# Expert outputs summed into two arrays of rows, even and odd, joined before attention

## What was changed

There is a second array `sum_odd` in DRAM, set to zero in the routing stage by eight stores. Experts with even numbers add into `sum_d`, those with odd numbers into `sum_odd`, and GpSimd's wait for the expert before is gone. At the end SyncE loads `sum_d` into `x_sb` once expert 14 has landed, and `sum_odd` into `lat` after expert 15. VectorE adds batches 0 to 3, GpSimd 4 to 7. VectorE's adds stand ahead of its `full_batches` section, GpSimd's ahead of its own.

```diff
@@ -967,6 +967,7 @@
         pathf_ok, px_ok, x_ok, var_ok, st_ok, xn_ok = (sem(n) for n in ("pathf_ok", "px_ok", "x_ok", "var_c", "st_c", "xn_ok"))
         pt_ok, xnT_ok, pl_ok, sub_ok, exp_ok, cs_ok = (sem(n) for n in ("pt_ok", "xnT_ok", "pl_ok", "sub_ok", "exp_ok", "cs_ok"))
         NCONST = 10
+        zero_rows, zero_set = sb("zero_rows", [S, D]), sem("zero_set")
         cs0, hot_ok, rank_ok = (sem(n) for n in ("cs0", "hot_ok", "rank_ok"))
         block = ctx.enter_context(nc.Block())
 
@@ -981,16 +982,20 @@
                              res["path"][b, 0:P * (CT - 1), ST - S:ST].rearrange("(t p) j -> p t j", p=P)).then_inc(path_in[b], 16)
                 sp.dma_start(pathb[0:CR[-1], b * CT + CT - 1, :], res["path"][b, P * (CT - 1):C, ST - S:ST]).then_inc(path_in[b], 16)
             load_rows(sp, io, res, B - 1)
+            sp.wait_ge(zero_set, 1)
+            for b in range(B):
+                sp.dma_start(res["sum_odd"][b * S:(b + 1) * S, :], zero_rows[:, :]).then_inc(kept_rows, 16)
             sp.dma_start(res["W_first"], io["W1"][0].rearrange("(k p) h -> p k h", p=P)).then_inc(res["w1_in"][0], 16)
             sp.dma_start(res["W_second"], io["W2"][0].rearrange("(j p) d -> p j d", p=P)).then_inc(res["w2_in"][0], 16)
             for b in range(B):
                 sp.wait_ge(xn_ok, b + 1)
                 sp.dma_start(res["sum_d"][b * S:(b + 1) * S, :], x_sb[:, b, :]).then_inc(kept_rows, 16)
                 sp.dma_start(res["xn_d"][b * S:(b + 1) * S, :], xn[:, b, :]).then_inc(kept_rows, 16)
-            sp.wait_ge(kept_rows, 32 * B)
+            sp.wait_ge(kept_rows, 48 * B)
 
         @block.gpsimd
         def _(pool):
+            pool.memset(zero_rows[:, :], 0.0).then_inc(zero_set, 1)
             pool.iota(iota_e[:, :], pattern=[[1, E_N]], base=0, channel_multiplier=0,
                       allow_small_or_imprecise_dtypes=True).then_inc(cs_ok, 1)
             pool.memset(before[:, :], 0.0).then_inc(cs0, 1)
@@ -1013,7 +1018,7 @@
             pool.memset(res["gidx"][:, NT:NTB], 0).then_inc(cs_ok, 1)
 
             pool.wait_ge(idx_ok, 1)
-            pool.wait_ge(kept_rows, 32 * B)
+            pool.wait_ge(kept_rows, 48 * B)
             for i, to in enumerate((res["xg_sb"][:, 0, 0:DQ], res["xg_sb"][:, 1, 0:DQ], res["xg_sb"][:, 0, DQ:D])):
                 pool.indirect_dma_start(out=to, out_offset=None, in_=half_rows(res["xn_d"]),
                                         in_offset=bass.IndirectOffsetOnAxis(ap=res["gidx"][:, i:i + 1], axis=0)).then_inc(res["xg_in"][i], 16)
@@ -1255,7 +1260,7 @@
     xt_mm, xt_ok, t_mm, y_mm, py_rd, y_ok = (sem(n) for n in ("xt_mm", "xt_okd", "t_mm_e", "y_mm", "py_rd", "y_ok"))
     last_out, more_out, zeros = sem("last_out"), sem("more_out"), sem("zeros_e")
     from_ok = sem("from_ok")
-    took = sem("took_e")
+    took, added = sem("took_e"), res["added"]
     first_chunk = res["table"]
 
     def chunks_of(eng, e):
@@ -1304,12 +1309,13 @@
         sp.dma_start(res["Wq"], io["Wq"].rearrange("(k p) n -> p k n", p=P)).then_inc(res["wq_in"], 16)
         sp.dma_start(res["Wo"], io["Wout"].rearrange("(k p) n -> p k n", p=P)).then_inc(res["wo_in"], 16)
 
-        more = sp.value_load(first_chunk[0:1, 2 * E_N + 1:2 * E_N + 2], min_val=E_N, max_val=CHUNKS - E_N)
-        sp.wait_ge(last_out, 16 * E_N + 16)
-        sp.wait_ge(more_out, 16 * more + 16)
-        sp.sem_inc(took, 1)
-        for b in range(B):
-            sp.dma_start(x_sb[:, b, :], res["sum_d"][b * S:(b + 1) * S, :]).then_inc(x_back[b], 16)
+        for n, into, sums in ((E_N - 1, x_sb, res["sum_d"]), (E_N, res["lat"], res["sum_odd"])):
+            more = sp.value_load(first_chunk[0:1, E_N + 1 + n:E_N + 2 + n], min_val=n, max_val=CHUNKS - E_N)
+            sp.wait_ge(last_out, 16 * n + 16)
+            sp.wait_ge(more_out, 16 * more + 16)
+            sp.sem_inc(took, 1)
+            for b in range(B):
+                sp.dma_start(into[:, b, :], sums[b * S:(b + 1) * S, :]).then_inc(x_back[b], 16)
 
     def expert_pe(pe):
         def first_layer(c, w, part):
@@ -1468,10 +1474,10 @@
             pool.indirect_dma_start(out=ahead, out_offset=None, in_=half_rows(res["xn_d"]),
                                     in_offset=bass.IndirectOffsetOnAxis(ap=from_row[:, 0:1], axis=0)).then_inc(xg_in[2], 16)
 
-        def scatter(c, y, to_row, y_out):
+        def scatter(c, sums, y, to_row, y_out):
             pool.wait_ge(y_ok, c)
             pool.sem_inc(took, 1)
-            pool.indirect_dma_start(out=half_rows(res["sum_d"]), out_offset=bass.IndirectOffsetOnAxis(ap=to_row[:, 0:1], axis=0),
+            pool.indirect_dma_start(out=half_rows(sums), out_offset=bass.IndirectOffsetOnAxis(ap=to_row[:, 0:1], axis=0),
                                     in_=y, in_offset=None, compute_op=ALU.add).then_inc(y_out, 16)
 
         for y in (y_more, y_last):
@@ -1482,14 +1488,15 @@
         with pool.Fori(0, E_N - 1, 2) as e:
             for u in range(2):
                 m0, m1 = earlier_more(pool, e + u)
+                sums = (res["sum_d"], res["sum_odd"])[u]
                 with pool.Fori(m0 + 1, m1 + 1) as m:
                     gather(m + e + u)
-                    pool.wait_ge(last_out, 16 * e + 16 * u + 16)
-                    pool.wait_ge(more_out, 16 * m0 + 16)
-                    pool.sem_inc(took, 1)
-                    scatter(m + e + u, y_more, to_more, more_out)
+                    scatter(m + e + u, sums, y_more, to_more, more_out)
                 gather(m1 + e + u + 1)
-                scatter(m1 + e + u + 1, y_last, to_last, last_out)
+                scatter(m1 + e + u + 1, sums, y_last, to_last, last_out)
+        for b in range(B // 2, B):
+            pool.wait_ge(x_back[b], 32)
+            pool.tensor_tensor(x_sb[:, b, :], x_sb[:, b, :], res["lat"][:, b, :], ALU.add).then_inc(added, 1)
 
     return last_out, expert_sp, expert_pe, expert_act, expert_pool, expert_dve
 
@@ -1909,7 +1916,8 @@
 
             def variances(m):
                 for b in (2 * m, 2 * m + 1):
-                    dve.wait_ge(x_back[b], 16)
+                    if b == B // 2:
+                        dve.wait_ge(res["added"], B // 2)
                     ins = dve.bn_stats(stats[:, b, :], x_sb[:, b, :])
                 link(ins)
                 for b in (2 * m, 2 * m + 1):
@@ -1937,6 +1945,10 @@
             expert_dve(dve)
             dve.wait_ge(res["vec_in"], 48)
             link(dve.scalar_tensor_tensor(qk_scale[:, :], gammas[:, 0:1], -DH ** -0.5, gammas[:, 1:2], ALU.mult, ALU.mult))
+            for b in range(B // 2):
+                dve.wait_ge(x_back[b], 32)
+                dve.tensor_tensor(x_sb[:, b, :], x_sb[:, b, :], lat[:, b, :], ALU.add).then_inc(res["both_in"], 1)
+            dve.wait_ge(res["both_in"], B // 2)
             full_dve(dve)
             for m in range(B // 2 + 1):
                 if m < B // 2:
@@ -2196,8 +2208,7 @@
                 dve.wait_ge(s_did, per * r + count[0])
                 dve.sem_inc(took, 1)
 
-            for x_in in res["x_back"]:
-                dve.wait_ge(x_in, 16)
+            dve.wait_ge(res["added"], B // 2)
             dve.wait_ge(d_in, 48 * r + 48)
             dve.tensor_copy(rows[0:S, CT, :], x_sb[:, bass.ds(b, 1), :].rearrange("p o d -> p (o d)"))
             dve.drain()
@@ -2650,7 +2661,7 @@
         res["wi_in"], res["head_sub"], res["head_exp"] = sem("wi_in"), sem("head_sub"), sem("head_exp")
         res["wkv_in"], res["wq_in"], res["wo_in"], res["vec_in"] = sem("wkv_att"), sem("wq_att"), sem("wo_att"), sem("vec_in")
         res["x_back"] = [sem(f"x_back{b}") for b in range(B)]
-        res["c_in"] = sem("c_in")
+        res["c_in"], res["added"], res["both_in"] = sem("c_in"), sem("added"), sem("both_in")
         res["rows_in"] = [sem(f"rows_in{b}") for b in range(B)]
         res["path_in"] = [sem(f"path_in{b}") for b in range(B)]
         res["p_out"] = [sem(f"p_out{b}") for b in range(B)]
@@ -2711,6 +2722,7 @@
     sc = {"dist": nc.dram_tensor("dist", (8, CP, ST), FP32, kind="Internal").ap(),
           "xn_d": nc.dram_tensor("xn_d", (XT, D), FP32, kind="Internal").ap(),
           "sum_d": nc.dram_tensor("sum_d", (XT + P, D), FP32, kind="Internal").ap(),
+          "sum_odd": nc.dram_tensor("sum_odd", (XT + P, D), FP32, kind="Internal").ap(),
           "k_d": nc.dram_tensor("k_d", (8, P, D), FP32, kind="Internal").ap(),
           "v_d": nc.dram_tensor("v_d", (8, P, D), FP32, kind="Internal").ap(),
           "path": nc.dram_tensor("path", (8, CP, ST), BF16, kind="Internal").ap()}
```

## The program it belongs to

```python
x = x + _L0_xattn_ref(ctx_1024, _layernorm(x))          # path alignment
x = x + _L0_ffn_ref(_layernorm(x), ...)                 # 16 experts, 3 of them for each row
x = x + _L1_xattn_ref(ctx_1024, _layernorm(x), mask, ...)
x = x + _L1_ffn_ref(_layernorm(x), ...)

# _L0_ffn_ref
hidden = relu(einsum('btd,edh->bteh', x, W1) + b1)
expert_out = einsum('bteh,ehd->bted', hidden, W2) + b2
return einsum('bte,bted->btd', gate_topk, expert_out)
```

## Where the time went without the edit

| what | before |
|---|---|
| time, median of 3 (lowest, highest) | 1165.15 us (1162.83, 1170.13) |
| profiled execution: its time, its span | 1162.24 us, 1160.5 us |
| TensorE busy over the span | 1031.1 us (89%) |
| VectorE, ScalarE, GpSimd busy | 523.6, 346.2, 267.4 us |
| granted clock 744.5 to 750.2, 750.2 to 754.0, 754.0 to 758.4 | 0.86, 0.50, 0.84 |
| scatter-adds, each on GpSimd, and to landing (median) | 45, 1.59 us, 4.1 us |
| GpSimd idle until `sum_d<-att,to_last` had landed | 76.4 us in 15 waits |
| two chunks without a gap: scatter-adds start at | 511.06 and 518.91 us |
| a scaled output ready (L1442), the chunk of the second group below | 500.92 + 0.36 us |
| VectorE add of 100x512 into x (L1154), median | 688 ns |

### One profiled run, no edit

The page is one execution under the profiler, slowest core; times in us unless marked ns, Lnnn a source line. Parts: engine busy times, 40 slices in busy tenths (PEclk is TensorE's granted clock), DMA queues, the critical chain, the costliest instruction groups (busy, mean ns, idle before and its releaser), DMA issues. The chain is left out here.

```text
span 1160.5 us, 19539 instructions
## 1 busy us (share of the span) xinstructions
PE 1031.1 (89%) x6297; PEld 638.0 (55%) x6298; DVE 523.6 (45%) x2008; ACT 346.2 (30%) x900; POOL 267.4 (23%) x371
## 2 busy tenths in 40 slices
PE   8966679936968999999999999799999989999997
PEld 8952235523455566565665665565456655555553
DVE  7848888883672222222222222266855543212212
ACT  4625766761121122222222222153254410000000
POOL 1862211220012223233332323300030001111111
PEclk9989899967988899999999999999999989999999
DMA  8966005127515485767777754660030014000000
GB/s 324 249 154 227 1 0 190 56 102 177 196 43 186 140 255 142 250 210 241 236 240 242 212 179 116 189 181 1 1 146 1 2 19 145 1 0 1 19 10 28
DMA packets 74653, 148.29 MB, mean 128 GB/s; under 512 B 12930, under 2 KB 24970, under 8 KB 73758
## 3 DMA queue, kind: packets, MB, share of 16 engines
q1 hardware_dynamic: 63750, 129.11, 33.3%
q0 software_dynamic: 9520, 14.56, 6.1%
q10 hardware_dynamic: 1320, 3.84, 1.3%
HBM read 128.16 MB, written 19.33 MB: 127 GB/s over the span
## 5 line engine op out<-in xcount | busy, mean ns | idle before, releaser
L2600 DVE SCALAR_TENSOR_TENSOR tiles<-bf,shared 128x400 f32<-128x400 f32 x64 | 32.4, 567 | 129.9 <-PE bf L2519 129.6
L2534 PE MATMUL acc<-tiles 128*128 128x400 f32 x256 | 90.7, 506 | 0.0
L1320 PE MATMUL ba<-shared,att 128*64 128x256 f32 x736 | 90.2, 388 | 0.0
L1343 PE MATMUL ba<-shared,att 128*64 128x256 f32 x736 | 83.4, 379 | 0.9 <-ACT att L1416 0.9
L1320 PE MATMUL ba<-Wmem,att 128*64 128x256 f32 x672 | 82.4, 388 | 1.0 <-ACT att L1397 0.5
L1343 PE MATMUL ba<-Wmem,att 128*64 128x256 f32 x704 | 81.1, 384 | 0.0
L1437 DVE TENSOR_TENSOR att<-ba,att 128x256 f32<-128x256 f32 x45 | 19.1, 425 | 136.1 <-PE ba L1343 136.1
L1474 POOL DMA_INDIRECT sum_d<-att,to_more x29 | 46.3, 1595 | 143.2 <-DMA sum_d<-att,to_last 76.4
L2493 PE MATMUL bf<-shared,Wmem 128*128 128x400 f32 x192 | 71.8, 511 | 2.3 <-PEq L53 1.6
L1432 DVE TENSOR_SCALAR att<-ba,b 128x64 f32<-128x64 f32 x180 | 39.2, 278 | 72.2 <-PE ba L1334 71.9
L1401 ACT COPY xg_sb<-xg_sb 128x256 f32<-128x256 f32 x46 | 18.6, 405 | 175.1 <-DMA xg_sb<-xn_d,from_row 175.1
(11 more groups left out here) (412 smaller groups left out, 1959.0 us busy)
## 6 DMA issues: line engine op xcount, KB each, us to landing
Wmem<-in_W SPq DMA_DIRECT2D x16, 2048.0 KB, 9.4
shared<-in_W SPq DMA_DIRECT2D x16, 2048.0 KB, 8.3
cT<-in_ctxT SPq DMA_DIRECT2D x8, 1444.0 KB, 15.0
ctx_rows<-in_ctx SPq DMA_DIRECT2D x8, 1280.0 KB
Wmem<-in_Wkv SPq DMA_DIRECT2D x2, 2048.0 KB, 8.6
tiles<-in_WoT SPq DMA_DIRECT2D x4, 1024.0 KB, 13.6
Wmem<-in_WiT SPq DMA_DIRECT2D x3, 1024.0 KB, 6.8
cost_mem<-dist SPq DMA_DIRECT2D x8, 330.6 KB, 5.1
```

Source lines behind the costliest of these rows:

```text
L1320: ins = pe.matmul(pa[part][h * Q:(h + 1) * Q, :], xT[:, k, :], w[:, k, h * HH + part * DQ:h * HH + (part + 1) * DQ], start=k == 0, stop=k ...
L1343: ins = pe.matmul(py[h * Q:(h + 1) * Q, :], hT[:, j, :], w[:, j, h * DQ:(h + 1) * DQ], start=j == 0, stop=j == HJ - 1)
L2534: ins = pe.matmul(acc[k][:, 0:NT4], WoT[:, f, k * P:(k + 1) * P], hs[i % 4][:, :], start=f == 0, stop=f == FJ - 1)
L2600: dve.scalar_tensor_tensor((h1[i % 4], h2[i % 2])[k][:, :], bank[i % NBK][:, 0:NT4], 0.0, wb[k][:, g * NT4:(g + 1) * NT4], ALU.max, ALU.mu ...
```

## Forecast, written ahead of the run

TensorE was taken to bound the expert stage with nearly gapless matmuls. From 1165.2 us, the handover adds 10.6 and the experts give back 0.5: 1175.3 us, predicted as 1175, range 1167 to 1180.

## On the chip

Run time went up by 0.9%.

The changed kernel takes 1177.07 us (median of 4 runs, 1166.71 to 1183.02), the kernel before in the same runs 1163.99 us (1160.95 to 1170.13). The ratio is 1.009, 95% interval 1.0047 to 1.0133: about 1% slower, a small change, but one whose interval excludes 1. (The ratio is an estimate of its own; the quotient of the two medians is 1.011.) The profiled execution of it was its fastest, 1166.71 us with a span of 1165.0 us; that of before had a span of 1160.5 us.

A forecast was written before the change was run, and what follows sets the result against it.

The forecast's parts named there:

- The late start of TensorE: Handover to attention: VectorE's wait for the second array, four adds and control code delay TensorE's warming matmuls by 10.6 us.
- No gain from the dropped wait: Expert stage: dropping GpSimd's wait leaves the late gathers late, as they were issued ahead of it; only 0.5 us back.
- the two reasons given: Expert stage: the gather TensorE lacked was late because it flew beside the scatter-add and a 2 MB weight load.
- The 0.5 us that the sum gave back: Expert stage: gain credited for scatter-adds issued earlier without GpSimd's wait, subtracted from the forecast time.
- a second cause: Expert stage: the scatter-add in flight, besides the 2 MB weight load, makes the gather late; no size of its own.
- The zero stores: Ahead of the first gather: 1.6 MB of stores fall into slack, with no time added.
- The early load of x: Last expert: the earlier load of x falls into idle queues, with no time added.
- the late signal: Handover: VectorE passes the full-batch section, whose end all engines wait for, only after its adds; TensorE starts 10.6 us later.

## Afterwards

### Why the prediction was right, and where its reasons fell short

**The main cause.** The kernel became slower because the attention stage now starts later, and dropping GpSimd's wait for the scatter-adds of the expert before gave nothing back. From the last scatter-add to the attention stage's first projection the changed kernel takes 32.9 us, where it took 21.9 us before: 11.0 us more, for loading and adding the second array there. With the handover changed alone (old wait kept, all experts into one array that is joined with x at the end) the kernel took 1174.48 us against 1162.58 us before, ratio 1.012. With the experts' part changed alone (two arrays, no wait, no joining) it took 1165.29 us against the same 1162.58 us, ratio 1.0015 with an interval from 0.999 to 1.004. The whole change measured 1177.07 us against 1163.99 us, ratio 1.009. I had predicted 1175 us, from 1167 to 1180.

**The late start of TensorE: right, to 0.1 us.** The prediction was that VectorE would wait for the second array, add four batches, and only then walk the control code ahead of the signal that releases all engines, so that the warming matmuls would start 10.6 us later. Counted from the issue of the last scatter-add they started 14.63 us later in the changed kernel and 3.95 us later before: 10.7 us more. Its terms held too. The fourth batch arrived 10.25 us after the scatter-add (10.01 before), its add took 0.69 us, the control code 3.7 us, and the warming matmuls 8.63 us (8.32 before): they began at a granted clock of 0.50, the lower of the two levels, in both traces, after 5.7 us of idle time in one and 16.4 us in the other. That they took as long as before is in part chance, as in the other kernels the same matmuls took 7.2 to 8.1 us. GpSimd's four adds ended at 759.19, ahead of the variances that need them at 762.37.

**No gain from the dropped wait: right in the main, and for one of the two reasons given.** The prediction said that the gathers which TensorE lacks are issued ahead of GpSimd's wait and are late because they fly beside a 2 MB load of weights. TensorE's waits for gathered rows were 20.6 us before and 18.2 us in the changed kernel, although GpSimd no longer waited, and all its idle time in the expert stage was 23.1 and 23.3 us. The 0.5 us that the sum gave back can't be seen: the two arrays alone measured 1.0015 of before. With the loads of both weight matrices cut to one eighth, and GpSimd's wait still in place, these waits fell to 1.0 us and the kernel took 1135.79 us against 1164.99 us, ratio 0.9798, more than those waits explain; 7.5 us of it are TensorE's busy time, which fell for a reason that is not shown. With the second layer's weights alone cut they stayed at 17.4 us: the freed gather took 2.8 us instead of 6.2, and the next one ran into the load of the first layer's weights and took 6.6 us. The prediction named the scatter-add beside the load as a second cause, and that part was wrong: it flew ahead of the gather of 2.8 us too, and is not what makes it late. The page "DMA: Bandwidth & Descriptors" of the Trainium skill (section "Issuing engines are not separate DMA queues") says that transfers started by ScalarE, SyncE or GpSimd end up on the same 16 DMA engines and interleave there; these runs agree, with 6.2 and 2.8 us for the same gather beside a full load and a cut one.

**The zero stores: right.** They were to fall into slack. They put the first weight load back from 282.11 to 290.49 us, and the routing stage took 84.81 us against 84.91.

**The early load of x: wrong in a small step.** The load of the first array into x, now issued during the last expert, was to pass through idle queues. It was issued at 727.16, and the gather issued at 730.32 was copied at 736.18, 5.9 us later, where its counterpart before took 3.3 us (735.52 to 738.81). TensorE then waited 2.03 us at the last chunk's second layer, against 0.90 before: 1.1 us that the sum had not. The three other kernels with this early load waited 1.99 to 2.55 us there, and the one with two arrays but without it 0.90.

**What the prediction did not see.** It named one chain, the late signal, and no second one behind it. There is one. With VectorE's adds moved behind the control code, the warming started 4.05 us after the last scatter-add again, but the kernel still took 1171.03 us against 1162.58, ratio 1.007: TensorE waited 6.49 us for the first normalised batch. From the last scatter-add to the first projection it took 21.9 us before, 32.9 us in the changed kernel and 29.3 us there. So of 11.0 us the order of the signal alone makes 3.6 us (2.4 us if the kernel with the handover alone, 31.7 us, is taken for the changed one). The other 7.4 us belong to a second chain of nearly the same length, hidden under the first: the fourth batch arrived 11.40 us after the last scatter-add against 10.01 before (1.4 us more), from its arrival to the first transposes it took 6.7 us against 2.1 (4.6 more), and from there to the first projection 11.2 against 9.8 (1.4 more). The middle part is the largest. Before, the variances of three batches were done when the fourth arrived; now all four adds stand ahead of the first variance. Beside GpSimd's adds, two operations of VectorE on 100x2 elements took 1.06 and 1.07 us instead of 0.17, which is 1.8 us of it. In the last part TensorE, behind its wait of 6.49 us, started at a granted clock of 0.50.

Spreading the adds by pairs did not free this chain (1170.42 us against 1164.99, ratio 1.0064). VectorE takes the variances of batches 2 and 3 ahead of normalising batches 0 and 1, so the first transposes wait for the fourth arrival in either order of the adds; it came after 11.7 us there, and VectorE's operations behind it again fell into the time of GpSimd's adds. The parts are read from one trace of each kernel; none of them was run alone, and why the fourth batch arrives later is open.

**The spread.** The profiled execution of the changed kernel was its fastest, 4.5 us above that of before and not 13, since its experts and its attention ran at a higher mean clock than those of the profiled execution before (0.99 and 1.00 against 0.98 and 0.98). One pair of traces is no measure of the whole difference here. The handover is a steadier one: from the last scatter-add to the first projection it took 32.9 us in the whole change and 31.7 us with the handover alone, 11.0 and 9.8 us more than before.

### What to carry to other kernels

Ask of a wait whether the thing that is late was issued before it or after it. Here 76.4 us of GpSimd's idle time stood in front of scatter-adds, and dropping them gave TensorE nothing: the gathers that it waited for, 20.6 us in all, had been issued earlier, and were late beside weight loads.

Work that joins two buffers at a stage's border can be paid in full, as here, even where the wait that it relieves was hidden. If it must stand there, keep it behind every signal that other engines wait for, and count each chain through the border on its own, as mending one leaves the next.

### What the runs showed of the hardware

- A gather of 128 half rows (128 KB) has landed and its copy begins 2.8 to 3.2 us after its issue with the weight loads cut to 0.25 MB and none issued close behind it. Beside loads of 2 MB it is 4.0 to 5.2 us when one is issued 0.5 to 0.7 us behind it and the one ahead is over 12 us old, 6.0 to 6.3 us when one was issued 3.9 us ahead of it (both in the kernel before), and 6.4 to 6.7 us when one follows within 0.2 us (in the kernel with the second layer's loads cut).
- While GpSimd runs a float32 add of 100x512 out of SBUF (1.26 us each), VectorE's tensor-scalar operations stretch: from 0.17 us to between 1.06 and 1.29 us for 100x2 elements, and from 1.00 to 2.92 us for two of 100x512. The batch-norm statistics beside them kept their 1.28 us. The page "GPSIMD Engine Reference" of the Trainium skill (section "Specifications") says that GpSimd shares its SBUF interfaces with VectorE and contends with instructions in a 2-port mode or with two SBUF inputs; the stretched operations here have one input tensor, which fits the first kind, and the trace can't show the mode.
- Passing this kernel's conditional section, which is not taken, costs VectorE 3.7 us of control code in the changed kernel and 4.0 us with the handover alone, with no visible instruction; before the change its 3.9 us were hidden under a DMA.
- After 6.49 us of waiting TensorE was at a granted clock of 0.50, the lower of its two levels, for at least 2.1 us, and its next work ran slower: 8 transposes took 1.60 us instead of 0.85 and 12 warming passes 2.42 us instead of 1.53.
